# Order of casts, bank copies, weight sums and shared adds in a mixture-of-experts stage; three more raw buffers

### What is the reference?

```
# x: 625 x 1024; rg, ru: 8 x 1024 x 4096; rd: 8 x 4096 x 1024; sg, su: 1024 x 8192; sd: 8192 x 1024
xn = layernorm(x)
x = x + gnn(xn, W, a, src, dst) + linear_attention(xn, w_qkv, w_out, b_out)
xf = layernorm(x)
probs = softmax(rmsnorm(xf) @ router_w.T)
topk_p, topk_i = top_k(probs, 2)                  # capacity 97 tokens for each expert
xg = xf[dispatch]                                 # 8 x 97 x 1024
gate = silu(einsum('ech,ehi->eci', xg, rg))
up = einsum('ech,ehi->eci', xg, ru)
eout = einsum('eci,eih->ech', gate * up, rd)
routed = scatter_add(eout * weight)
shared = silu(xf @ sg) * (xf @ su) @ sd
out = x + shared + routed
```

### What does the change do?

- `RAW` goes from 5 to 8 raw buffers, and since 30 blocks are no multiple of 8, the slot is counted over q (`raw_at_`, `raw_sem`, `raw_full`). The room comes from eout_st, which is gone (POOL stores eout itself and clears it afterwards), from xg, which now lies on r_h, and from e7, s_silu and s_up, which lie on sh_hi and sh_lo. The gather of the next expert's xg now waits until the last turn of r_h of the step before the expert changes.
- ACT in `step`: the bank copy after the first product stands ahead of the cast of unit 4, the next casts follow one place later.
- DVE in `factors`: the sums of S3 ahead of the first split, the sums of S1 ahead of the split of S2.
- DVE: the splits of units 27 to 29, `routed_inner(1)` and `turned_lo(0)` stand between the shared adds instead of ahead of them.
- In the part before the first step and in FIRST, squares go to ACT, S is in two halves, and small things move.

```diff
-RAW = 5
+RAW = 8
...
+    def raw_at_(q, b):
+        return raw[(q * BLK + b) % RAW]
+    def raw_sem(q, b):
+        return sem(f"raw_in{(q * BLK + b) % RAW}")
+    def raw_full(e, q, b):
+        return e * (16 * Q * BLK // RAW) + 16 * ((q * BLK + b) // RAW + 1)
...
         def turn_over(e):
             pool.wait_ge(sem("rd_added"), e * (2 * Q) + 2)
-            pool.wait_ge(sem("xgT_ps"), e * 2 + 2)
-            pool.sem_inc(sem("turns"), 1)
-            nc.gpsimd.tensor_copy(eout_st[:], eout[:]).then_inc(sem("eout_copied"), 1)
-            pool.wait_ge(sem("eout_copied"), e + 1)
+            pool.dma_start(eout_d[bass.ds(e * CAP, CAP), :], eout[:]).then_inc(sem("eout_stored"), 16)
+            pool.wait_ge(sem("eout_stored"), e * 16 + 16)
             pool.sem_inc(sem("turns"), 1)
             nc.gpsimd.memset(eout[:], 0.0).then_inc(sem("eout_clear"), 1)
-            pool.dma_start(eout_d[bass.ds(e * CAP, CAP), :], eout_st[:]).then_inc(sem("eout_stored"), 16)
-            pool.wait_ge(sem("eout_stored"), e * 16 + 16)
         with pool.Fori(0, E - 1) as e:
             turn_over(e)
+            pool.wait_ge(sem("t_done"), e * (2 * Q) + 2 * Q)
             pool.sem_inc(sem("turns"), 1)
...
# ACT, step
             for u in range(4):
                 hi(u)
-            hi(4)
-            shared_seeds(0, (5,), (6,))
+            shared_seeds(0, (), (4,), (5,), (6,))
...
# DVE, factors
+                sums(F_S3)
                 lo(order.s + F_A11)
-                sums(F_S3)
                 lo(order.s + F_S3)
                 sums(F_S2)
+                dve.wait_ge(sem("lo_done"), count(e, q, U, U + order.s + F_A11 + 1))
+                sums(F_S1)
                 lo(order.s + F_S2)
-                sums(F_S1)
                 lo(order.s + F_A12)
+                sums(F_S4)
                 lo(order.s + F_S1)
-                sums(F_S4)
                 lo(order.s + F_A22)
                 lo(order.s + F_S4)
...
# DVE, step
-            for u in range(21, 30):
+            for u in range(21, 27):
                 lo(u)
-            routed_inner(1)
-            turned_lo(0)
             for n in range(2 * NT):
                 shared_add(n)
+                if n < 3:
+                    lo(27 + n)
+                if n == 3:
+                    routed_inner(1)
+                if n == 4:
+                    turned_lo(0)
             turned_lo(1)
```

More of the change, by code:

```diff
@@ L174, in build @@
     ident = place("ident", [P, P], F32)
-    ones = place("ones", [P, P], F32)
-    tri = place("tri", [P, P], BF16)
-    ones_b = place("ones_b", [P, P], BF16)
+    iotaslot = place("iotaslot", [TP, E], F32)
     pos_u = place("pos_u", [P, 2, 8], U32)
@@ L200, in build @@
     early_end = here()
-    out_at = here()
-    eout_st = place("eout_st", [CAP, D], F32)
-    xg = place("xg", [GROWS, D], F32, at=out_at)
     y_at = here()
+    eout_at = here()
     eout = place("eout", [CAP, D], F32)
+    sh_at = here()
     sh_hi = place("sh_hi", [P, 2, NP2], F32R)
+    sh_lo_at = here()
     sh_lo = place("sh_lo", [P, 2, NP2], F32R)
+    s_gate = place("s_gate", [P, 2, NP2], F32, at=sh_at)
+    s_up = place("s_up", [P, 2, NP2], F32, at=sh_lo_at)
     xgT_at = here()
@@ L210, in build @@
     xgT_lo = place("xgT_lo", [P, KT * CAP], F32R)
[L211 to L216, removed]
     r_h_at = here()
     r_h = [place(f"r_h{i}", [CAP, HALF], F32) for i in range(2)]
+    xg = place("xg", [GROWS, D], F32, at=r_h_at)
     assert here() <= 229344, here()
@@ L262, in build @@
     att = [place(f"att{i}", [TP, D], F32, at=h_at + i * 4 * D) for i in range(2)]
-    sq = place("sq", [TP, D], F32, at=out_at)
-    sq_v = place("sq_v", [TP, D], F32, at=s_at)
+    sq = place("sq", [TP, D], F32, at=raw_at + 6 * 4096)
+    sq_v = place("sq_v", [TP, D], F32, at=raw_at + 7 * 4096)
     k_at = here()
@@ L268, in build @@
     y = place("y", [TP, NT, D], F32, at=y_at)
-    assert h_at <= early_at and early_end <= out_at <= k_at + 4 * D, (h_at, early_at, early_end, k_at)
+    assert h_at <= early_at and early_end <= y_at, (h_at, early_at, early_end, y_at)
     scr = place("scr", [TP, D], F32, at=k_at)
@@ L289, in build @@
     iota8 = place("iota8", [TP, E], F32)
-    iotaslot = place("iotaslot", [TP, E], F32)
+    ones = place("ones", [P, P], F32)
+    tri = place("tri", [P, P], BF16)
+    ones_b = place("ones_b", [P, P], BF16)
     iotacap = place("iotacap", [TP, CAP], F32)
@@ L312, in build @@
     assert buf_at[1] + 2 * 6272 <= h_at
-    S = place("S", [TP, NT, E, CAP], BF16, at=xgT_end - 7776)
-    assert NT * E * CAP * 2 <= 7776 and xgT_end - 7776 >= xgT_at - 4 * NP2
+    S = [place(f"S{i}", [TP, NT, E // 2, CAP], BF16, at=at) for i, at in enumerate((xgT_at, eout_at))]
+    assert NT * E // 2 * CAP * 2 <= 4096
     cursor[0] = hT_at
@@ L327, in build @@
     tok_at = raw_at + RAW * 4096
-    got_at = [out_at, r_h_at, hT_at, xgT_at]
+    got_at = [eout_at, r_h_at, hT_at, xgT_at]
     for b in (B11, T3, T2):
@@ L456, in step @@
                     sp.wait_ge(sem("lo_done"), count(e, q, U, STEP.last_unit[b - RAW + BLK] + 1))
-                sp.dma_start(raw[b % RAW][:].rearrange("p (k n) -> p k n", k=v.shape[1]),
-                             v).then_inc(sem(f"raw_in{b % RAW}"), 16)
+                sp.dma_start(raw_at_(q, b)[:].rearrange("p (k n) -> p k n", k=v.shape[1]),
+                             v).then_inc(raw_sem(q, b), 16)
         sp.wait_ge(sem("fe_used"), FE_Q + 2 * PAIRS)
-        step(0, 0, FIRST, slice(0, RAW))
+        step(0, 0, FIRST, slice(0, 6))
         for t in range(NT):
@@ L465, in _ @@
                 sp.dma_start(y_rows_t[t, rows], y[rows, t, :]).then_inc(sem("y_stored"), 16)
-        step(0, 0, FIRST, slice(RAW, BLK))
+        sp.wait_ge(sem("ms_done"), 4)
+        sp.wait_ge(sem("sums_y"), 1)
+        step(0, 0, FIRST, slice(6, BLK))
         for q in range(1, Q):
@@ L522, in _ @@
         nc.gpsimd.memset(vv[:, :, :, P:VW], 1.0).then_inc(sem("v_ones"), 1)
[L524 to L527, removed]
         pool.wait_ge(sem("tok_done"), 1)
@@ L536, in _ @@
         gather()
+        link(nc.gpsimd.memset(eout[:], 0.0))
+        pool.sem_inc(sem("eout_clear"), 1)
         def turn_over(e):
             pool.wait_ge(sem("rd_added"), e * (2 * Q) + 2)
-            pool.wait_ge(sem("xgT_ps"), e * 2 + 2)
-            pool.sem_inc(sem("turns"), 1)
-            nc.gpsimd.tensor_copy(eout_st[:], eout[:]).then_inc(sem("eout_copied"), 1)
-            pool.wait_ge(sem("eout_copied"), e + 1)
+            pool.dma_start(eout_d[bass.ds(e * CAP, CAP), :], eout[:]).then_inc(sem("eout_stored"), 16)
+            pool.wait_ge(sem("eout_stored"), e * 16 + 16)
             pool.sem_inc(sem("turns"), 1)
             nc.gpsimd.memset(eout[:], 0.0).then_inc(sem("eout_clear"), 1)
-            pool.dma_start(eout_d[bass.ds(e * CAP, CAP), :], eout_st[:]).then_inc(sem("eout_stored"), 16)
-            pool.wait_ge(sem("eout_stored"), e * 16 + 16)
         with pool.Fori(0, E - 1) as e:
             turn_over(e)
+            pool.wait_ge(sem("t_done"), e * (2 * Q) + 2 * Q)
             pool.sem_inc(sem("turns"), 1)
@@ L631, in factor_hi @@
             else:
-                act.wait_ge(sem(f"raw_in{r % RAW}"), count(e, q, 16 * BLK // RAW, 16 * (r // RAW + 1)))
+                act.wait_ge(raw_sem(q, r), raw_full(e, q, r))
             act.wait_ge(sem("unit_used"), count(e, q, U, u + 1 - RING + USED0))
-            nc.scalar.copy(c_hi[u % RING][:], raw[r % RAW][:]).then_inc(sem("hi_done"), 1)
+            nc.scalar.copy(c_hi[u % RING][:], raw_at_(q, r)[:]).then_inc(sem("hi_done"), 1)
         act.wait_ge(sem("indices"), 1)
@@ L701, in _, with squares, copy_y @@
         factor_hi(0, 0, FIRST, F_S3)
[L703 to L706, removed]
+        def squares(t, n):
+            act.wait_ge(sem("y_done"), t + 1)
+            if n:
+                act.wait_ge(sem("ms_done"), n)
+            nc.scalar.activation(sq[:], y[:, t, :], ACT.Square,
+                                 accum_out=rr["ms"][:, t:t + 1]).then_inc(sem("ms_done"), 1)
+        def copy_y(t):
             for half in range(2):
@@ L713, in _ @@
                         nc.scalar.copy(f32(b)[:, :, cols[0]], ps[:, :, cols[1]]).then_inc(sem("y_copied"), 1)
+        for t in range(NT):
+            act.wait_ge(sem("var_done"), t + 2)
+            nc.scalar.activation(rstd[:, t:t + 1], mv[:, t, 1:2], ACT.Sqrt).then_inc(sem("std_done"), 1)
+            if t in (2, 3):
+                squares(t - 2, t - 2)
+            if t == 3:
+                copy_y(0)
+        for t in range(1, NT):
+            copy_y(t)
         def block_hi(b):
@@ L721, in block_hi @@
             nc.scalar.copy(tok_hi[b][:], f32(b)).then_inc(sem("block_hi"), 1)
[L723 to L729, removed]
         def rms_root():
@@ L749, in hi @@
                 r = order.raw(u)
-                act.wait_ge(sem(f"raw_in{r % RAW}"), count(e, q, 16 * BLK // RAW, 16 * (r // RAW + 1)))
+                act.wait_ge(raw_sem(q, r), raw_full(e, q, r))
```

(78 more changed lines are left out.)

### What does the profiler show before the change?

How to read it: one execution, slowest core, us unless ns; L and a number is a source line. 1 busy time by engine, 2 the same in 40 slices (tenths; PEclk the granted TensorE clock), 3 DMA queues, 4 the chain that set the end, 5 groups by cost and what they waited for, 6 DMA issues and landing times.

```text
span 3158.5 us, 45576 instructions
## 1 busy us (share of the span) xinstructions
PE 2935.2 (93%) x16145; PEld 2463.7 (78%) x16145; DVE 2251.9 (71%) x2725; ACT 1497.6 (47%) x1948; POOL 75.7 (2%) x81
## 2 busy tenths in 40 slices
PE   8999998999999999999999999999999999999996
PEld 8996998777777777777777777777777777777765
DVE  8745246877777777777777777777777777777786
ACT  7621223555554555555544544444444454455562
POOL 0100000000000000000000000000000000000001
PEclk9999999999999999999999999999999999999998
DMA  3010121655656666555655555556555565555574
GB/s 102 34 54 27 55 86 33 216 200 188 204 200 200 200 200 212 200 192 192 208 191 194 197 197 188 189 192 196 198 190 195 195 205 189 195 201 204 200 273 163
DMA packets 265819, 549.53 MB, mean 174 GB/s; under 512 B 16412, under 2 KB 82204, under 8 KB 265437
## 3 DMA queue, kind: packets, MB, share of 16 engines
q1 hardware_dynamic: 261626, 532.20, 50.2%
q0 software_dynamic: 3936, 14.06, 1.5%
HBM read 537.49 MB, written 8.70 MB: 173 GB/s over the span
## 4 chain that ended last, share of the span: by engine, by line
PE 50%; DVE 19%; DMA 15%; issue 8%; ACT 7%; DVEq 0%; ACTq 0%; SPq 0%
PE ps L1799 12%; PE ps L1803 12%; PE ps L1802 12%; DVE c_lo L1342 7%; DMA raw<-in_L_ffn_rd 6%; DMA raw<-in_L_ffn_ru 5%; DMA raw<-in_L_ffn_sd 3%; ACT c_hi L752 3%; ACT c_hi L634 3%; PE ps L1541 3%; PE ps L1597 2%; PE ps L1598 2%; PE ps L1596 2%; DVE c_lo L1011 2%; PE ps L1656 1%
## 5 line engine op out<-in xcount | busy, mean ns | idle before, releaser
L1342 DVE TENSOR_TENSOR c_lo<-raw,c_hi 128x1024 fp32r<-128x1024 f32 x832 | 998.9, 1222 | 228.7 <-ACT c_hi L752 219.0
L752 ACT CAST c_hi<-raw 128x1024 fp32r<-128x1024 f32 x832 | 867.0, 1050 | 294.4 <-DMA raw<-in_L_ffn_rd 86.9
L1799 PE MATMUL ps<-tok_hi,c_hi 128*128 128x314 f32 x1792 | 581.7, 325 | 112.5 <-ACT ps L770 95.8
L1802 PE MATMUL ps<-tok_lo,c_hi 128*128 128x314 f32 x1792 | 574.5, 321 | 0.0
L1803 PE MATMUL ps<-tok_hi,c_lo 128*128 128x314 f32 x1792 | 573.7, 320 | 0.0
L1799 PEld LDWEIGHTS ps<-tok_hi,c_hi 128*128 128x128 f32 x1792 | 361.1, 201 | 126.9 <-ACT ps L770 79.4
L1799 PE MATMUL ps<-c_hi,xgT_hi 128*97 128x512 f32 x1024 | 404.2, 395 | 0.7 <-DVE xgT_lo L1398 0.7
L1803 PE MATMUL ps<-c_hi,xgT_lo 128*97 128x512 f32 x1024 | 403.5, 394 | 0.0
L1802 PE MATMUL ps<-c_lo,xgT_hi 128*97 128x512 f32 x1024 | 402.9, 393 | 0.0
L634 ACT CAST c_hi<-raw 128x1024 fp32r<-128x1024 f32 x224 | 231.2, 1046 | 311.2 <-DVE raw L993 88.0
L1011 DVE TENSOR_TENSOR c_lo<-raw,c_hi 128x1024 fp32r<-128x1024 f32 x224 | 273.6, 1223 | 135.8 <-ACT c_hi L634 117.1
(11 more groups left out here) (243 smaller groups left out, 3904.2 us busy)
## 6 DMA issues: line engine op xcount, KB each, us to landing
raw<-in_L_ffn_rg SPq DMA_DIRECT2D x256, 512.0 KB, 4.6
raw<-in_L_ffn_ru SPq DMA_DIRECT2D x256, 512.0 KB, 5.2
raw<-in_L_ffn_rd SPq DMA_DIRECT2D x256, 512.0 KB, 5.3
raw<-in_L_ffn_sg SPq DMA_DIRECT2D x64, 512.0 KB, 4.9
raw<-in_L_ffn_su SPq DMA_DIRECT2D x64, 512.0 KB, 4.6
raw<-in_L_ffn_sd SPq DMA_DIRECT2D x64, 512.0 KB, 5.0
wl<-in_L_mix_w_qkv SPq DMA_DIRECT2D x6, 2048.0 KB, 7.9
wl<-in_L_gnn_W SPq DMA_DIRECT2D x2, 2048.0 KB, 28.3
```

Of the source, the lines that this page charges most:

```text
L752: nc.scalar.copy(c_hi[u % RING][:], raw[r % RAW][:]).then_inc(sem("hi_done"), 1 + (U - UNITS) * (u == UNITS - 1))
L1342: V.tensor_tensor(c_lo[u % RING][:], raw[r % RAW][:], c_hi[u % RING][:].bitcast(F32), ALU.subtract).then_inc(sem("lo_done"), 1 + (U - UNIT ...
L1799: m = MM(out_, l_hi, r_hi, start=first, stop=False, skip_group_check=skip)
L1802: MM(out_, l_hi, r_lo, start=False, stop=False, skip_group_check=skip)
```

### What were the times without the change?

| | |
|---|---|
| time, median of three runs | 3164.91 us |
| profiled execution: its own time | 3160.23 us |
| its span | 3158.5 us |
| PE busy | 2935.2 us (93%) |
| DVE busy | 2251.9 us (71%) |
| ACT busy | 1497.6 us (47%) |
| DMA, mean over the span | 174 GB/s, q1 at 50.2% of 16 engines |
| mean granted TensorE clock | 0.969 |

### Faster or slower?

The kernel now needs 7.4% less time.

The changed kernel takes 2928.53 us (median of four runs, 2925.76 to 2931.58) against 3162.27 us before, a ratio of 0.9265 with a 95% interval of 0.9243 to 0.9287. That is faster by 234 us, half as much again as the 155 us that were forecast.

What follows compares the result with a forecast made beforehand. PE was taken to bound the kernel, busy for 93% of the span; waits of 86.1 + 59.5 = 145.6 us plus some 10 at both ends gave 155 us off, so 3010 us, with a range of 2985 to 3060.

Steps and rivals of the forecast that it cites:

- The idle time: PE's waits over the 28 steps, 86.1 us for ACT's bank copy and 59.5 for DVE's adds, go; 155 us with both ends.
- its work isn't changed. So the change can only win what PE waits.: PE, busy for 93% of the span, keeps its work, so only its waits can be won.
- The copy ahead of the cast: Start of a step on ACT: with the bank copy ahead of unit 4's cast, PE's 86.1 us wait should go entirely.
- the weight sums moved up on DVE: DVE, ahead of the first split: the sum uses idle DVE time; S2's split may come 1.22 us later without PE waiting.
- The adds: Shared down projection: PE's 59.5 us wait for DVE's adds goes, as three splits between the adds are hidden.
- the three buffers: Raw buffers for loads: they cost PE nothing and loads start earlier; no gain counted in the sum.
- The later gather of the next expert's rows: Gather of xg, seven times: some 12 us with issue, against some 11 of routed down and 12 of first products.

### Why was the prediction wrong?

**The main cause.** The change took 231 us off the profiled span (3158.5 to 2927.4), in two parts: 157.5 us of idle time of PE, and 73.6 us of PE's busy time, which is mostly matmuls that had run at 1.2 GHz behind those idle times and now run at 2.4 GHz. By the mean granted clock, half clock cost some 0.031 × 3158.5 = 98 us before and 0.011 × 2927.4 = 32 us after, an estimate that makes 66 us of the 73.6. The rest stays open; a likely source, only argued, is that each gap also takes away an overlap of two matmuls. Taken back one at a time from the changed kernel, the orders at the start of a step (on ACT the bank copy ahead of a cast, on DVE the weight sums ahead of splits) are worth 136 us (3064.6), and eight buffers for five together with the splits moved in between the adds 113 us (3041.4). The two make 249 us against 234 measured, so no third source of any size is needed, though they don't add exactly; the small moves in the part before the steps were not run by themselves.

**The idle time: right in its sum.** The prediction read the waits of PE for the bank copy and for the adds, took them away and forecast 155 us. PE idles 157.5 us less: the two waits went from 95.8 + 63.8 us to 1.4 us, 158.2 us less, and small waits that came and went beside them nearly cancel.

**The step that failed: "its work isn't changed. So the change can only win what PE waits."** The instructions are the same, but not their duration. PE's busy time, which the forecast left as it was, fell by 73.6 us. This term was put at nothing, and it is what put 2928.5 us below the lowest bound of 2985. Three runs show it. With the start order put back on both engines, 92.3 us of waiting returned and busy time rose by 49.6 us (3064.6 us). With the adds back and five buffers, the wait for the adds was 72.5 us and busy time rose by 38.9 us over five buffers alone (3041.4 us). And in the kernel before, with 20 useless matmuls in the wait for the copy in each of 30 steps and the copy as late as it was, the time fell from 3160.4 to 3112.4 us, the granted clock rising from 0.969 to 0.987. That run changed only what PE does during that wait, so it was the idle time there that had lowered the clock behind the copy. The mean of one matmul tells which wait slows which work. For the shared products behind the copy it was 325 ns before, 325 with the start order put back, 312 with only the wait for the adds back and 311 with the wait for the copy filled; for the shared down projection behind the adds it was 413, 399, 423 and 415 ns in the same kernels.

It could have been read before. The first matmul behind the 3.21 us wait stands in the trace with 0.63 us, where those of the same shape ahead of the wait have 0.31, and the profile's page gives a mean of 325 ns for this group where the median over two steps (1520 to 1690 us) is 308. The Trainium skill, in "TensorE: Matmul & The Clock Gate", Part 1, says that the array's clock is gated by how busy PE has been of late, with states of 1.2 and 2.4 GHz; the trace agrees, with a granted clock of 0.50 right behind the wait and 1.00 again from 1614 us on. The same page of the Trainium skill, in its list of terms, puts the penalty at about the throttled time times the share of the pulses left out; the 66 us above, an estimate of this kind from the mean granted clock, come near the 73.6 us measured.

**The copy ahead of the cast: right in its direction, overstated as "entirely".** The prediction gave the end of this wait to the copy's new place on ACT, and held that the weight sums moved up on DVE cost PE nothing. With the copy's new place but the weight sums left late, the kernel took 2964.9 us: the wait shrank to 17.1 us (from 92.3 with both orders old), and 6.3 us of waiting for splits stood beside it. The rest went only with the sums moved up (2928.5 us). That these cost PE nothing held: in the changed kernel PE waits 3.1 us in all for the splits at the start of a step.

**The adds: the right wait, and only half of its cause.** The prediction gave the whole wait, 63.8 us, to moving the splits between the adds, and said that the three buffers "cost PE nothing, and loads start earlier", with no gain in the sum. In fact either is enough: with the adds back behind the splits but eight buffers the time was 2924.8 us, with five buffers but the adds between 2939.8 us, with neither 3041.4 us. DVE was late at its adds because the splits ahead of them follow casts that waited for loads: 78.8 + 71.9 + 48.8 + 19.2 = 218.7 us of ACT's time between 640 and 2880 us before, and 1.3 us with eight buffers and the adds back.

**The later gather of the next expert's rows, expected to stay hidden: right.** The last one is issued at 2604.1 us and PE begins to turn its rows at 2626.0 us, 21.9 us later, with no wait of PE for it.

### What carries over to other kernels?

Price a wait of PE by what it does to the work behind as well: look at the granted clock and at the first matmuls after it; here waits of 2 to 3 us cost about half of their own length again (49.6 us of busy time for 92.3 us of waiting), and those of 0.7 us lowered no clock. When two parts of a change aim at one wait, their gains don't add: ask what made the late engine late (here loads, two stages up) before the gain is given to one of them. And where a wait can't be removed, filling it with matmuls into a bank that is written anew afterwards can pay: here it was worth 48 us of 3160.

### What did the runs show of the hardware?

That useless matmuls made the kernel faster: 600 of them, 91.9 us of work, moved the time from 3160.4 to 3112.4 us, since they took the place of 82 us of waiting (95.8 to 14.0) and kept the clock up. And that short gaps are enough: with only the waits for the copy put back, 92.3 us in 31 waits, one in each step of some 80 us, and PE busy for 95% of the span, the mean granted clock was 0.973 against 0.989. Behind the shorter and more broken waits for the adds it fell too. In the kernel before, PE idled 2.15 us until 1581.66 us; from 1582.45 us on, matmuls of the shared down projection take 0.59 to 0.63 us in place of 0.40, and the window behind shows 0.76 (columns as above):

```profile
1576.00:1580.00 4.00, 3.50 (x16) 2.47 (x14) 3.89 (x5) 3.14 (x5) 0.00 (x0) 1.00 0.84 286
1580.00:1584.00 4.00, 2.34 (x7) 1.91 (x8) 3.46 (x7) 0.00 (x0) 0.00 (x0) 0.81 0.92 292
1584.00:1588.00 4.00, 4.00 (x15) 3.08 (x15) 1.63 (x3) 0.00 (x0) 0.00 (x0) 0.76 0.21 73
```
